# A second attention with one keys-and-values product and its layer norm on ScalarE, and experts that gather stored normed rows

## The chip, the cores and the metric

One core of a Trainium2 chip runs the kernel. The metric is the device time of the core in microseconds (us). The engines are PE (TensorE), DVE (VectorE), ACT (ScalarE), POOL (GpSimd) and SP (SyncE, which here only issues transfers). Each runs its own instructions strictly in the order written, and they wait for each other through semaphores.

## The reference, cut to what matters

Four layers act on `x` (16 tiles of 128 rows by 256, float32). The change touches the last two.

```python
x = x + tanh(g_xattn[0]) * L0_xattn(layernorm(x), ctx)     # stage A
x = x + tanh(g_ffn[0])   * L0_ffn(layernorm(x))            # stage B
x = x + tanh(g_xattn[1]) * L1_xattn(layernorm(x), ctx)     # stage C
x = x + tanh(g_ffn[1])   * L1_ffn(layernorm(x))            # routing and stage F

def L1_xattn(audio, video):                # per tile
    Q = elu(audio @ Wq.T + bq) + 1
    K = elu(video @ Wk.T + bk) + 1
    V = video @ Wv.T + bv
    KV = K.T @ V;  K_sum = K.sum(0)
    out = (Q @ KV) / (Q * K_sum + 1e-6) @ Wo.T + bo
    return layernorm(audio + out) * gamma + beta

def L1_ffn(x):                             # top-1 of 8 experts
    p = softmax(x @ w_gate + b_gate);  e = argmax(p)
    return (relu(x @ W1[e] + b1[e]) @ W2[e] + b2[e]) * max(p)
```

## The kernel before, in words

Each engine has one program, written as software pipelines. `pipeline(eng, tiles, depth, step, then=...)` calls `step(t, q, live)` for t = 0, 1, 2, ...; in step t the part marked `k in live` works on tile t-k, and `q` is the parity of t, which picks one of two buffers. Its `then` chain interleaves the last steps of a stage (its drain) with the first steps of the next: after drain step 17 of stage B come step 0 of stage C, drain step 18, step 1 of C, drain step 19, step 2 of C, on every engine (LAG_C = 1). The order inside a step is written by hand, and it is the order of each engine's queue.

Stage A (`step_a`) is the first attention, stage B (`step_b`) the first feed-forward layer with its product-key experts. Stage C (`step_c`) has eight parts per tile (depth 8). For tile s: DVE takes the layer-norm statistics (`ln_stats`), POOL raises the variance to -1/2 (`ln_rstd`, L350), DVE applies the norm (`ln_apply`, L345), POOL adds the output bias (L499), PE transposes (L1091), makes the queries (L1255), keys (a bias row, L1273, and L1275) and values (L1277), then the key-value product (L1286), the numerator (L1296) and the output product (L1264). DVE makes the denominator and its reciprocal (L721, L740), the quotient (L772) and the residual sum (L746); a second layer norm follows (statistics on DVE, `scale_and_shift` on POOL: L472, L473, L476, the norm on ACT, L1006), POOL multiplies by gamma and adds (L492, L494, L496). A third norm (`xn3`, ACT, L1054) feeds the router's logits (L1305, L777). PE's order in a step before: transposes, queries, output product, keys and values, key-value product, numerator, logits.

SP loads the context tile of step t once the keys of tile t-2 are made (L385), then one sixteenth of the experts' weights (L391), and stores `x` of a finished tile to the DRAM tensor `tokens` (L396). The weights lie where stage B's tables lay, so the first of them waits for stage B's last tile:

```python
if 1 in live:
    if isinstance(t, int):
        sp.wait_ge(b["x"], T)
```

In the queue of SP this stands ahead of the context load of step 2.

After stage C comes the routing: 128-row slots of tokens are formed for each expert, 23 slots in all (SLOTS). Stage F (`step_f`) then runs over the slots. POOL gathers a slot's rows of `x` from `tokens` (L514), DVE and POOL norm them (`ln_stats`, `ln_rstd`, `ln_apply`), PE transposes them (L1091), 32 matmul instructions give the hidden layer (L1343), ACT applies the bias and relu (L1077), 16 give the output (L1357), DVE adds b2 and, with the same rows gathered again (`rows_late`), forms the result, and POOL scatters it (L527). DVE also copies the expert's W1 into place (L882) and the transposed rows out of PSUM (L885). On POOL each gather stands behind `ln_rstd` of the slot before it.

Of the kernel before, what the change touches and what calls it, by code (L numbers as in the profile page):

```python
# [19 lines left out]
F32 = mybir.dt.float32  # L20
# [5 lines left out]
SCRATCH = 8704  # L26
# [52 lines left out]
def build(nc, x, ctxT, rows, cols, w0, wup, wdn, wq, keys, demb, uemb, wkv, wqc, woc,  # L79
# [13 lines left out]
    with ExitStack() as ctx:  # L93
        tokens = nc.dram_tensor("tokens", (T * P, D), F32, kind="Internal").ap()

# [99 lines left out]
        v_c, at3 = carve(region3, at3, 2, D + 1)  # L195
        k1, at3 = carve(region3, at3, 2, D)
# [4 lines left out]
        xn3, at3 = carve(region3, at3, 2, D)  # L201
        assert at3 <= SCRATCH
# [33 lines left out]
        rows_out, at3 = carve(region3, at3, 2, D)  # L236
        rows_late, at3 = carve(region3, at3, 2, D)
        below, at3 = carve(region3, at3, P)
# [49 lines left out]
        assert col == NR  # L288

# [27 lines left out]
        def sems(prefix, names):  # L317
# [5 lines left out]
        c = sems("c", "ones ve rstd xn ab xT xTs kv vb kex k1 kvm kvms qT qex q1 den deni "  # L323
                      "num ao oo r ve2 rstd2 shift2 n ga be x")
        d = sems("d", "below ve rstd shift xn xT xTs lg lgs sh ex oh same cnt rank hot seated tables sei kept iota ld_b ld_w")
        routing = sem("routing")
        f = sems("f", "ix il ve rstd xn xT xTs h w1 hTa y yb yo tok")
# [38 lines left out]
        def _(sp):  # L366
# [13 lines left out]
            def load_c(t, q, live):  # L380
# [21 lines left out]
        def _(pool):  # L402
# [75 lines left out]
            def step_c(t, q, live):  # L478
                if 0 in live:
# [3 lines left out]
                if 6 in live:  # L483
                    pool.wait_ge(d["ve"], t - 5)
                    scale_and_shift(rstd3[:, q:q + 1], shift3[:, q:q + 1], ve3[:, q:q + 1], mv3[:, q, 0:1],
                                    d["rstd"], d["shift"], t - 6)
                if 5 in live:
                    s, r = t - 5, 1 - q
# [3 lines left out]
                    pool.tensor_tensor(res[:, r], res[:, r], r_gamma, ALU.mult).then_inc(c["ga"], 1)  # L492
                    pool.wait_ge(c["ga"], s + 1)
                    pool.tensor_tensor(res[:, r], res[:, r], r_beta, ALU.add).then_inc(c["be"], 1)  # L494
                    pool.wait_ge(c["be"], s + 1)
                    pool.tensor_tensor(x_at(s), x_at(s), res[:, r], ALU.add).then_inc(c["x"], 1)  # L496
                if 0 in live:
                    pool.wait_ge(c["xn"], t + 1)
                    pool.tensor_tensor(audio[:, tile_of(t)].rearrange("p a d -> p (a d)"), xn[:, q], r_bo, ALU.add)\  # L499
                        .then_inc(c["ab"], 1)  # L500
                if 4 in live:
                    pool.wait_ge(c["ve2"], t - 3)
                    scale_and_shift(rstd2[:, q:q + 1], shift2[:, q:q + 1], ve2[:, q:q + 1], mv2[:, q, 0:1],
                                    c["rstd2"], c["shift2"], t - 4)
            pipeline(pool, T, 4, step_a, then=(5, step_b, LAG_B, (8, step_c, LAG_C, None)))


# [3 lines left out]
            pool.wait_ge(d["kept"], 16 * T)  # L511

            def gather(rows, index, q, done):
                pool.indirect_dma_start(out=rows[:, q], out_offset=None, in_=tokens,  # L514
# [898 lines left out]
```

## Time and profile before

| | |
|---|---|
| median of 3 runs | 699.88 us (699.45 to 700.69) |
| profiled execution | 700.13 us, of which the span from first to last instruction 698.1 us |
| busy over the span | PE 624.3 us (89%), DVE 514.1 (74%), POOL 445.9 (64%), ACT 323.8 (46%) |
| stage A, stage B | about 0 to 60 us, 60 to 364 us |
| stage C | about 344 to 489 us; its first steps lie between the last of B |
| routing | 489 to 507 us |
| stage F | 507 to 698 us |

The share of an engine is an average over stages with different limits. What sets the end of a stage is read from the chain of waits, which goes back from the last instruction to whatever released each step, and from the busy time inside that stage.

### The profile page before, as it was taken

What the parts mean: (1) busy time and instruction counts of PE and PEld (TensorE: products, weight loads), DVE (VectorE), ACT (ScalarE), POOL (GpSimd) and SP (SyncE); (2) the same over time, 40 slices, a digit from 0 to 9 for tenths busy, and PEclk for the clock granted to TensorE, in tenths of its full rate; (3) what the DMA queues carried; (4) which work ended last, traced back from release to release, by engine and by line L of the source; (5) the groups of instructions that cost most, each with busy time, mean ns of one, the idle gap of its engine ahead of it and who ended that gap; (6) DMA issues with size and microseconds to landing.
All of it is one profiled execution on the core that took longest, in us unless ns stands there. A gap on an engine that the chain in (4) does not pass through costs nothing.

```text
span 698.1 us, 13267 instructions
## 1 busy us (share of the span) xinstructions
PE 624.3 (89%) x3556; PEld 518.9 (74%) x3557; DVE 514.1 (74%) x1355; ACT 323.8 (46%) x702; POOL 445.9 (64%) x460
## 2 busy tenths in 40 slices
PE   5796879999999999998899999995559999999993
PEld 5693657777777777776688888883449999999992
DVE  2584899999999999999827999984734555554441
ACT  3473466666666666665435555553013323233230
POOL 2122697999999999999732767766034655556551
PEclk9997799999999999999999999996559999999998
DMA  6632000000000000000008565620101111211110
GB/s 228 256 98 75 0 2 0 1 2 1 0 0 0 0 0 0 0 0 1 0 5 320 163 214 162 206 95 29 62 18 49 52 60 44 62 37 54 51 35 9
DMA packets 19727, 41.72 MB, mean 60 GB/s; under 512 B 4013, under 2 KB 12206, under 8 KB 19056
## 3 DMA queue, kind: packets, MB, share of 16 engines
q1 hardware_dynamic: 14400, 26.24, 11.6%
q0 software_dynamic: 3312, 8.13, 4.1%
q10 hardware_dynamic: 1984, 6.98, 2.7%
q8 instruction: 14, 0.23, 0.1%
q14 instruction: 17, 0.14, 0.1%
HBM read 37.14 MB, written 5.11 MB: 61 GB/s over the span
## 4 chain that ended last, share of the span: by engine, by line
PE 46%; DVE 27%; issue 16%; DMA 7%; POOL 2%; DVEq 1%; ACT 1%; SPq 0%; POOLq 0%; ACTq 0%
PE bank L1357 9%; DVE kept_dots L604 8%; DVE region L609 6%; PE table_dots L1343 5%; DMA region<-tokens,index_in 4%; PE kept_dots L1343 4%; PE table_dots L1201 3%; PE bank L1091 2%; PE kept_dots L1275 2%; DMA ctxb<-in_ctxT 2%; PE bank L1131 2%; PE kept_dots L1277 2%; PE table_dots L1286 2%; PE bank L1255 2%; PE bank L1296 2%
## 5 line engine op out<-in xcount | busy, mean ns | idle before, releaser
L435 POOL TENSOR_TENSOR region<-region 128x1024 f32<-128x1024 f32 x64 | 124.8, 1962 | 13.1 <-PE bank L1161 13.1
L350 POOL TENSOR_TENSOR rstd<-ve,neg_half 128x1 f32<-128x1 f32 x55 | 30.7, 559 | 94.6 <-DVE ve L341 52.0
L443 POOL TENSOR_TENSOR region<-region 128x1088 f32<-128x1088 f32 x32 | 82.1, 2566 | 9.4 <-ACT region L949 9.4
L949 ACT ACTIVATE region<-region,rz 128x1088 f32<-128x1088 f32 x64 | 76.3, 1199 | 17.9 <-DVE region L609 10.4
L1357 PE MATMUL bank<-region 128*128 x368 | 83.4, 380 | 0.8 <-DVE region L865 0.8
L604 DVE SCALAR_TENSOR_TENSOR kept_dots<-region,table_dots 128x1024 f32<-128x1024 f32 x64 | 81.7, 1276 | 2.0 <-issue 1.8
L1152 PEld LDWEIGHTS bank<-xT,region 128*128 128x128 f32 x512 | 65.7, 202 | 16.5 <-ACT region L955 9.0
L609 DVE TENSOR_TENSOR region<-kept_dots,region 128x1024 f32<-128x1024 f32 x64 | 77.3, 1208 | 0.0
L1357 PEld LDWEIGHTS bank<-region 128*128 128x128 f32 x368 | 68.1, 190 | 9.5 <-issue 1.2
L514 POOL DMA_INDIRECT region<-tokens,index_in x23 | 35.5, 1543 | 61.5 <-DVE region L875 38.9
L1152 PE MATMUL bank<-xT,region 128*128 128x128 f32 x512 | 66.5, 286 | 7.9 <-ACT region L955 7.9
L1077 ACT ACTIVATE region<-table_dots,region 128x128 f32<-128x128 f32 x96 | 27.4, 368 | 86.5 <-PE table_dots L1343 86.5
L1144 PE MATMUL bank<-region 128*128 128x256 f32 x256 | 61.8, 385 | 2.1 <-DVE xs L702 2.1
L1201 PE MATMUL table_dots<-region,xT 128*128 128x512 f32 x128 | 59.2, 605 | 3.8 <-DVE kept_dots L604 2.6
L1168 PE MATMUL bank<-region 128*128 128x256 f32 x256 | 57.9, 379 | 0.0
L1144 PEld LDWEIGHTS bank<-region 128*128 128x128 f32 x256 | 47.1, 194 | 8.0 <-DVE xs L702 2.7
L1168 PEld LDWEIGHTS bank<-region 128*128 128x128 f32 x256 | 47.4, 190 | 5.8
L961 ACT ACTIVATE region<-bank 128x512 f32<-128x512 f32 x32 | 19.1, 596 | 69.1 <-PE bank L1161 69.1
L1077 ACT ACTIVATE region<-kept_dots,region 128x128 f32<-128x128 f32 x88 | 25.1, 368 | 52.1 <-PE kept_dots L1343 52.1
L1343 PEld LDWEIGHTS table_dots<-xT,region 128*128 128x128 f32 x384 | 47.5, 202 | 2.4 <-DVE xT L885 1.8
L1343 PE MATMUL table_dots<-xT,region 128*128 128x128 f32 x384 | 47.7, 285 | 1.4 <-DVE xT L885 1.4
L1201 PEld LDWEIGHTS table_dots<-region,xT 128*128 128x128 f32 x128 | 23.2, 191 | 30.5 <-issue 23.0
(200 smaller groups left out, 1359.9 us busy)
## 6 DMA issues: line engine op xcount, KB each, us to landing
region<-in_w SPq DMA_DIRECT2D x32, 512.0 KB, 4.8
ctxb<-in_ctxT SPq DMA_DIRECT2D x32, 128.0 KB, 2.1
xs<-in_x SPq DMA_DIRECT2D x16, 128.0 KB, 2.3
tokens<-xs SPq DMA_DIRECT2D x16, 128.0 KB, 4.4
region<-in_demb ACTq DMA_DIRECT2D x1, 1024.0 KB, 4.7
region<-in_wup ACTq DMA_DIRECT2D x1, 1024.0 KB, 7.2
region<-in_wdn ACTq DMA_DIRECT2D x1, 1024.0 KB, 8.7
region<-in_uemb ACTq DMA_DIRECT2D x1, 1024.0 KB, 11.1
```

Source lines behind the costliest of these rows:

```text
L435: pool.tensor_tensor(score[:, r, h, 0:HID].rearrange("p (a b) -> p a b", b=NK), simE[:, r, h, 0:NX].unsqueeze(2).to_broadcast([P, NX, NK]) ...
L443: pool.tensor_tensor(score[:, q, h + 1], score[:, q, h], score[:, q, h + 1], ALU.add)\
L604: dve.scalar_tensor_tensor(out=kept_dots[:, :], in0=score[:, r, h, 0:HID], scalar=top[:, r, h, TOP - 1:TOP], in1=table_dots[:, :], op0=ALU ...
L609: dve.tensor_tensor(score[:, r, h, 0:HID], kept_dots[:, :], score[:, r, h, 0:HID], ALU.mult)\
L949: act.activation(score[:, q, h], score[:, q, h], ACT.Silu, scale=rz[:, q, h:h + 1])\
L1077: last = act.activation(hTd[:, r, m * P:(m + 1) * P], banks[2 + 2 * r + g][:, (m % 4) * P:(m % 4 + 1) * P], ACT.Relu, bias=b1s[:, bass.ds( ...
L1144: last = pe.matmul(y_b, hT[:, r, m * P:(m + 1) * P], wdns[:, m], start=(m == 0), stop=False)
L1152: last = pe.matmul(up_b[:, m * P:(m + 1) * P], wups[:, k, (4 * g + m) * P:(4 * g + m + 1) * P], xT[:, q, k], start=(k == 0), stop=(k == KC ...
L1168: last = pe.matmul(y_b, pickT[:, q, m * P:(m + 1) * P], uembs[:, m], start=False, stop=(m == IC - 1))
L1201: last = pe.matmul(banks[2 + g], xT[:, q, k], dembs[:, k, g * BANK:(g + 1) * BANK], start=(k == 0), stop=(k == KC - 1))
L1343: last = pe.matmul(banks[2 + 2 * r + g][:, m * P:(m + 1) * P], w1_slot[r][:, k, (4 * g + m) * P:(4 * g + m + 1) * P], xT[:, r, k], start=( ...
L1357: last = pe.matmul(banks[6][:, 0:D], hTd[:, q, m * P:(m + 1) * P], w2s[:, bass.ds(e, 1), m].rearrange("p a n -> p (a n)"), start=(m == 0), ...
```

## The change

In stage C the keys and values come from one product 512 wide per half of the contraction (`wkvs[:, k]` whole), without the bias row; DVE adds both biases in one instruction 512 wide into a joint buffer `kv_c`, and ACT then takes exp and relu of the keys from there. The first norm of the stage goes from DVE's `ln_apply` to ACT (`Identity` with scale and shift), and POOL runs `scale_and_shift` for it where it ran `ln_rstd`. The stage has seven parts instead of eight, with a new order on every engine: keys and values stand first in PE's step and are made for tile t in step t, and PE's first transposes stand near the end of it. `xn3` is also stored to a new DRAM tensor `normed`; in stage F the gather for the hidden layer reads `normed`, so PE transposes the gathered rows as they are, and `ln_stats`, `ln_rstd` and `ln_apply` leave that stage. The gather then waits for the transposes of two slots back.

```diff
@@ load_c (SP)
                 if 7 in live:
                     sp.wait_ge(c["x"], t - 6)
                     sp.dma_start(tokens[bass.ds((t - 7) * P, P), :], x_at(t - 7)).then_inc(d["kept"], 16)
+                    sp.wait_ge(d["xn"], t - 6)
+                    sp.dma_start(normed[bass.ds((t - 7) * P, P), :], xn3[:, 1 - q]).then_inc(kept_n[1 - q], 16)
@@ step_c (POOL), new order: bias add, third norm, first norm, gamma and beta, second norm
+                if 1 in live:
+                    pool.wait_ge(c["xn"], t)
+                    pool.tensor_tensor(audio[:, tile_of(t - 1)].rearrange("p a d -> p (a d)"), xn[:, 1 - q], r_bo, ALU.add)\
+                        .then_inc(c["ab"], 1)
...
-                    ln_rstd(pool, q, t, c["ve"], c["rstd"])
+                    wait(pool, c["xn"], t - 1)
+                    pool.wait_ge(c["ve"], t + 1)
+                    scale_and_shift(rstd[:, q:q + 1], shift[:, q:q + 1], ve[:, q:q + 1], mv[:, q, 0:1],
+                                    c["rstd"], c["shift"], t)
@@ step_c (DVE)
-                    ln_apply(dve, xn[:, q], x_at(t), q, t, c["rstd"], c["xn"])
...
-                    dve.tensor_tensor(v_c[:, r, 0:D], banks[5][:, 0:D], r_bv, ALU.add).then_inc(c["vb"], 1)
+                if 0 in live:
+                    dve.wait_ge(c["kv"], t + 1)
+                    wait(dve, c["kvm"], t - 1)
+                    dve.tensor_tensor(kv_c[:, q, 0:2 * D], banks[1][:], r_bkv, ALU.add).then_inc(c["vb"], 1)
@@ step_c (ACT)
+                if 1 in live:
+                    s, r = t - 1, 1 - q
+                    act.wait_ge(c["vb"], s + 1)
+                    wait(act, c["k1"], s - 1)
+                    act.activation(kexp[:, r], kv_c[:, r, 0:D], ACT.Exp).then_inc(c["kx"], 1)
+                    act.wait_ge(c["kx"], s + 1)
+                    act.activation(kv_c[:, r, 0:D], kv_c[:, r, 0:D], ACT.Relu).then_inc(c["kex"], 1)
...
+                if 0 in live:
+                    if isinstance(t, int) and t < 2:
+                        act.wait_ge(b["xT"], T)
+                    held(act, c["shift"], 2 * t + 2)
+                    wait(act, c["xT"], t - 1)
+                    wait(act, c["ab"], t - 1)
+                    act.activation(xn[:, q], x_at(t), ACT.Identity, bias=shift[:, q:q + 1],
+                                   scale=rstd[:, q:q + 1]).then_inc(c["xn"], 1)
@@ step_c (PE), new order: keys and values, numerator, third transposes, queries, key-value product, logits, transposes, output
-                    pe.matmul(banks[4][:, 0:D], ones[0:1, :], r_bk[0:1], start=True, stop=False)
-                    for k in range(KC):
-                        pe.matmul(banks[4][:, 0:D], ctxb[:, r, k], wkvs[:, k, 0:D], start=False, stop=(k == KC - 1))
-                    for k in range(KC):
-                        last = pe.matmul(banks[5][:, 0:D], ctxb[:, r, k], wkvs[:, k, D:2 * D],
-                                         start=(k == 0), stop=(k == KC - 1))
...
+                if 0 in live:
+                    if isinstance(t, int) and t == 0:
+                        pe.wait_ge(ld_cw, 48)
+                        pe.wait_ge(b["ex"], T)
+                    pe.wait_ge(ld_cc[q], loads(t, q))
+                    wait(pe, c["vb"], t)
                     for k in range(KC):
+                        last = pe.matmul(banks[1][:], ctxb[:, q, k], wkvs[:, k], start=(k == 0), stop=(k == KC - 1))
                     last.then_inc(c["kv"], 1)
...
+                if 0 in live:
+                    if isinstance(t, int) and t == 0:
+                        pe.wait_ge(b["act2"], 2 * T)
+                    pe.wait_ge(c["xn"], t + 1)
+                    wait(pe, c["xTs"], t)
+                    transpose2(banks[6], xn[:, q], c["xT"])
@@ step_f (POOL)
-                if 1 in live:
-                    ln_rstd(pool, 1 - q, t - 1, f["ve"], f["rstd"])
                 if 0 in live:
                     held(pool, f["ix"], t + 1)
-                    held(pool, f["xn"], t - 1)
-                    gather(rows_in, index_in, q, ld_row)
+                    held(pool, f["xT"], t - 1)
+                    gather(rows_in, normed, index_in, q, ld_row)
@@ step_f (DVE)
-                if 1 in live:
-                    dve.wait_ge(ld_row[r], loads(u, r))
-                    ln_stats(dve, rows_in[:, r], r, u + 3 * T, f["ve"])
...
-                if 1 in live:
-                    ln_apply(dve, xn[:, r], rows_in[:, r], r, u, f["rstd"], f["xn"])
@@ step_f (PE)
-                    pe.wait_ge(f["xn"], t + 1)
+                    held(pe, ld_row[q], loads(t, q))
                     wait(pe, f["xTs"], t)
-                    transpose2(banks[0], xn[:, q], f["xT"])
+                    transpose2(banks[0], rows_in[:, q], f["xT"])
```

## Rows read from the trace of the kernel before

**Rows 1.** Stretches: us, busy PE, PEld, DVE, ACT, POOL; PEclk, DMA, GB/s.
```profile
...
397.00:461.00 64.00, 63.91 (x380) 53.83 (x380) 59.33 (x172) 36.90 (x113) 46.47 (x101) 1.00 0.58 188
527.00:672.60 145.60, 144.99 (x1001) 136.53 (x1001) 74.08 (x218) 45.59 (x161) 82.71 (x79) 1.00 0.18 51
...
```

**Rows 2.** Chain that ended last, 425 to 440 us: start, us, what.
```profile
...
424.77 0.62 PE kept_dots L1273 x2
425.39 1.06 PE kept_dots L1275 x4
426.46 0.86 PE kept_dots L1277 x4
...
429.08 0.35 PE bank L1305 x4
429.43 0.66 PE bank L1091 x4
...
431.84 0.62 PE kept_dots L1273 x2
...
```

**Rows 3.** The same chain in the second layer's loop.
```profile
...
92.78 1.73 PE bank L1212 x4
...
```

**Rows 4.** Groups by line, 404.19 to 453.67 us: busy, mean ns | idle before.
```profile
...
L472 POOL TENSOR_TENSOR rstd<-ve,neg_half 128x1 f32<-128x1 f32 x14 | 8.4, 597 | 0.0
...
L345 DVE TENSOR_SCALAR xn<-xs,mv,rstd 128x256 f32 x7 | 5.2, 744 | 0.0
L499 POOL TENSOR_TENSOR region<-xn,rowb 128x256 f32 x7 | 5.1, 727 | 0.0
...
L1054 ACT ACTIVATE region<-xs,shift,rstd 128x256 f32 x7 | 4.2, 602 | 0.0
...
L473 POOL TENSOR_TENSOR shift<-mv,minus_one 128x1 f32<-128x1 f32 x14 | 3.4, 240 | 0.0
...
L761 DVE TENSOR_TENSOR region<-kept_dots,rowb 128x256 f32<-128x256 f32 x7 | 2.8, 402 | 0.0
...
```

**Rows 5.** Groups by line, 60 to 345 us.
```profile
...
L675 DVE TENSOR_TENSOR region<-bank,max_b 128x512 f32<-128x512 f32 x16 | 10.8, 678 | 0.0
...
```

**Rows 6.** Groups by line, 500 to 698 us.
```profile
...
L345 DVE TENSOR_SCALAR xn<-region,mv,rstd 128x256 f32<-128x256 f32 x23 | 9.3, 406 | 2.1 <-POOL rstd L350 2.1
...
```

**Rows 7.** Timeline, 340 to 370 us: start, us, engine, line.
```profile
...
353.50 2.48 POOL L467 TENSOR_TENSOR region<-region 128x1088 f32<-128x1088 f32 x1
...
```

**Rows 8.** Chain that ended last, 340 to 375 us.
```profile
...
356.62 1.73 PE bank L1144 x8
...
365.89 4.52 DMA ctxb<-in_ctxT
...
```

**Rows 9.** PE's timeline, 16 to 26 us; idle before it in brackets.
```profile
...
21.35 1.19 PE L1131 MATMUL bank<-ctxb,region 128*128 128x128 f32 x8 [4.10 <-DMA ctxb<-in_ctxT]
...
```

**Rows 10.** Busy time by stretch, columns as in rows 1.
```profile
...
20.00:28.00 8.00, 6.04 (x35) 4.92 (x36) 3.17 (x13) 2.31 (x10) 0.55 (x1) 0.79 0.82 323
...
```

**Rows 11.** Timeline, 460 to 489.5 us.
```profile
...
460.11 0.69 PE L1273 MATMUL kept_dots<-rowb,ones 1*128 1x256 f32 x2
...
488.83 0.17 DVE L777 TENSOR_TENSOR logits<-bank,rowb 128x8 f32<-128x8 f32 x1 [3.95 <-PE bank L1305]
...
```

**Rows 12.** Timeline, 505 to 532 us.
```profile
...
510.57 0.43 DVE L337 BATCH_NORM_STATS2 stats<-region 128x6 f32<-128x256 f32 x1 [4.20 <-DMA region<-tokens,index_in]
...
512.76 0.66 PE L1091 MATMUL bank<-ident,xn 128*128 128x128 f32 x2 [7.20 <-DVE xn L345]
...
514.84 6.61 PE L1343 MATMUL table_dots<-xT,region 128*128 128x128 f32 x32 [1.42 <-DVE xT L885]
...
522.32 3.84 PE L1343 MATMUL kept_dots<-xT,region 128*128 128x128 f32 x32 [0.65 <-DVE xT L885]
...
526.93 3.62 PE L1357 MATMUL bank<-region 128*128 x16
...
```

**Rows 13.** PE's timeline, 660 to 675 us.
```profile
...
672.39 0.44 PE L1091 MATMUL bank<-ident,xn 128*128 128x128 f32 x2 [0.61 <-DVE xn L345]
...
```

More of the change, by code:

```diff
@@ L511, in _, with gather @@
             pool.wait_ge(d["kept"], 16 * T)
-            def gather(rows, index, q, done):
-                pool.indirect_dma_start(out=rows[:, q], out_offset=None, in_=tokens,
+            for q in range(2):
+                pool.wait_ge(kept_n[q], 8 * T)
+            def gather(rows, table, index, q, done):
+                pool.indirect_dma_start(out=rows[:, q], out_offset=None, in_=table,
                                         in_offset=bass.IndirectOffsetOnAxis(ap=index[:, q:q + 1], axis=0))\
@@ L1047, in step_c @@
                     for k in range(KC):
-                        last = act.activation(kvs[:, q, k], banks[2 + k][:, 0:D + 1], ACT.Copy)
+                        last = act.activation(kvs[:, r, k], banks[2 + k][:, 0:D + 1], ACT.Copy)
                     last.then_inc(c["kvms"], 1)
-                if 6 in live:
-                    s = t - 6
-                    held(act, d["shift"], 2 * s + 2)
-                    held(act, d["xT"], s - 1)
-                    act.activation(xn3[:, q], x_at(s), ACT.Identity, bias=shift3[:, q:q + 1],
-                                   scale=rstd3[:, q:q + 1]).then_inc(d["xn"], 1)
-            pipeline(act, T, 4, step_a, then=(5, step_b, LAG_B, (8, step_c, LAG_C, None)))
+            pipeline(act, T, 4, step_a, then=(5, step_b, LAG_B, (7, step_c, LAG_C, None)))
             act.wait_ge(d["lgs"], T)
@@ L1281, in step_c @@
                     s = t - 2
-                    pe.wait_ge(c["k1"], s + 1)
-                    pe.wait_ge(c["vb"], s + 1)
-                    wait(pe, c["kvms"], s)
-                    for k in range(KC):
-                        last = pe.matmul(banks[2 + k][:, 0:D + 1], k1[:, q, k * P:(k + 1) * P], v_c[:, q],
-                                         start=True, stop=True)
-                    last.then_inc(c["kvm"], 1)
-                if 3 in live:
-                    s, r = t - 3, 1 - q
                     pe.wait_ge(c["kvms"], s + 1)
@@ new lines, in step_c @@
+                if 1 in live:
+                    s, r = t - 1, 1 - q
+                    if isinstance(t, int) and t == 1:
+                        pe.wait_ge(b["zz"], HEADS * T)
+                        pe.wait_ge(b["pick"], HEADS * T)
+                        pe.wait_ge(b["tailz"], T)
+                        pe.wait_ge(c["ones"], 1)
+                    pe.wait_ge(c["xTs"], s + 1)
+                    wait(pe, c["qex"], s)
+                    for o in range(KC):
+                        for k in range(KC):
+                            last = pe.matmul(banks[4][:, o * P:(o + 1) * P], wqcs[:, k, o * P:(o + 1) * P], xT[:, r, k],
+                                             start=(k == 0), stop=(k == KC - 1))
+                    last.then_inc(c["qT"], 1)
+                    pe.wait_ge(c["k1"], s + 1)
+                    wait(pe, c["kvms"], s)
+                    for k in range(KC):
+                        last = pe.matmul(banks[2 + k][:, 0:D + 1], kv_c[:, r, k * P:(k + 1) * P], kv_c[:, r, D:2 * D + 1],
+                                         start=True, stop=True)
+                    last.then_inc(c["kvm"], 1)
@@ L1306, in step_c @@
                     last.then_inc(d["lg"], 1)
-            pipeline(pe, T, 4, step_a, then=(5, step_b, LAG_B, (8, step_c, LAG_C, None)))
+                if 0 in live:
+                    if isinstance(t, int) and t == 0:
+                        pe.wait_ge(b["act2"], 2 * T)
+                    pe.wait_ge(c["xn"], t + 1)
+                    wait(pe, c["xTs"], t)
+                    transpose2(banks[6], xn[:, q], c["xT"])
+                if 2 in live:
+                    s = t - 2
+                    if isinstance(t, int) and t == 2:
+                        pe.wait_ge(b["x"], T)
+                    pe.wait_ge(c["ao"], s + 1)
+                    wait(pe, c["r"], s)
+                    for k in range(KC):
+                        last = pe.matmul(banks[7][:, 0:D], den[:, q, k], wocs[:, k], start=(k == 0), stop=(k == KC - 1))
+                    last.then_inc(c["oo"], 1)
```

265 lines of the change are left out of this document (115 added, 150 removed).

## The prediction

> **What bounds the kernel now.** I read the busy time by stretch first. From 397 to 461 us, the steady part of stage C, PE is busy 63.91 of 64 us at full clock, DVE 59.33, POOL 46.47, ACT 36.90; from 527 to 672.6 us, most of stage F, PE is busy 144.99 of 145.6 [rows 1]. So in both stages PE alone sets the pace; what other engines give up pays only where PE waits: at the edges. The chain of waits then gives PE's share piece by piece. One step of stage C runs from one bias row (L1273) at 424.77 to the next at 431.84: 7.07 us, all of it PE [rows 2].
>
> **The change: the steady step of stage C.** PE loses the bias row, 0.62 us, and its products of 1.06 and 0.86 become four instructions 512 wide [rows 2]. Stage B has four such instructions with the same contraction in its similarity product: 1.73 us [rows 3]. So PE's step becomes 7.07 - 0.62 - 1.92 + 1.73 = 6.26 us. Bounds of this term: 1.73 is a full-clock row of the same shape, and nothing suggests less; if the merging gave nothing, the step would be 6.45.
>
> The other engines must keep up with 6.26. A step before is 7.07 of those 64 us, hence DVE 6.55 busy, POOL 5.13, ACT 4.08. DVE loses the norm, 0.74, and the 256-wide bias add, 0.40 [rows 4], and gains a 512-wide one from PSUM, 0.68 by stage B's row [rows 5]: 6.09. POOL gains the two small instructions of the shift, 0.24 each: 5.61. ACT gains one norm, 0.60 [rows 4]: 4.68. All lie below 6.26, DVE by only 0.17. Hand-offs: I laid one step out by the written orders, PE's keys and values at 0. They take 1.73, numerator, transposes and queries another 2.1, so the queries end at 3.8; ACT has their exps at 5.2, DVE can take them then, which puts its 512-wide add near 4.1 and needs it by 6.3; the first norm's statistics reach POOL, then ACT, which has it at about 4.1 of the same step, where PE wants it at 5.1. The smallest spare time I find is about 1 us, so I take 6.26. The new waits: ACT waits inside the pair exp, relu, for itself; that costs ACT a tenth and is hidden in its 1.5 us of spare time. SP now waits for `xn3` and behind that stand the next context and weight loads; `xn3` is ready just when PE releases the next context load, and that load is asked for 10 us before its use, so I cost it at nothing; if the cover failed it would show as PE waiting on the context DMA. The extra store is 128 KB per step; DMA share is 0.58 [rows 1], and one more small store on top of 1.3 MB does not fill it.
>
> A rule of the Trainium skill bears on DVE's term. The norm on DVE takes 744 ns in stage C [rows 4] and 406 in stage F [rows 6]: 338 ns of it is standing still. The page SBUF - State Buffer, section Who interferes with whom, says that such an instruction and one of POOL exclude each other for their whole length, that DVE instructions with two SBUF inputs do so too, and that issue order decides who blocks. By my sum the 338 ns vanish with the instruction; by the rule they may reappear on another pair. That is the first rival.
>
> **The start of stage C.** Here the new order costs time. In step 0 PE's transposes of tile 0 wait for DVE, POOL and ACT in turn, which delays stage B's drain step 18 by about half a microsecond; nothing later hangs on that. In step 1 they stand ahead of drain step 19 and need ACT's norm of tile 1. POOL is in stage B's last sum until 353.50 + 2.48 = 355.98 [rows 7]; then come the bias add 0.73 and rstd and shift, 0.60 + 0.24 + 0.23, and ACT's norm 0.60 [rows 4]: 358.4, transposes until 358.75. In the trace of before drain step 19 starts at 356.62 [rows 8]. So stage B's last tile is 2.15 us later, and with it SP's first weight load and the context of tile 2, which is asked for at 365.89 and takes 4.52 [rows 8]: it lands at 372.55 instead of 370.4. Before, PE had the queries and keys of tile 1 to make in that time and waited 0.4. In the new order keys and values of tile 2 stand first, everything before them is done, and PE idles from about 366.4 to 372.5.
>
> What follows a hole of that length the trace shows at the kernel's start: PE waits 4.10 us for a context load until 21.35 [rows 9], and over the 8 us from 20 to 28 the granted clock is 0.79 on average [rows 10], in other words at the lower of its levels, 1.2 GHz, for (1 - 0.79) x 2 x 8 = 3.4 us. Work done at half speed for 3.4 us costs 1.7. I add 1.7 (bounds: 0 if the clock stays up, 3.4 if it is down twice as long).
>
> From 372.5 on: step 2 and 3 lack the third transposes and the logits (0.33 and 0.35, [rows 2]), PE needs 5.6; in steps 4 and 5 DVE already has its full 6.09. So the keys of tile 6 start at 372.5 + 1.7 + 2 x 5.6 + 2 x 6.1 = 397.6, and those of tile 15, nine steps on, at 397.6 + 9 x 6.26 = 453.9. Before it was 460.11, and from there 28.72 us to the last logits at 488.83 [rows 11]. That drain is latency: statistics, POOL, ACT, POOL's three instructions, again statistics, POOL, ACT, PE. Its parts are the same; one step of eight falls away, but what sets it is the chain, so I take only 0.7 off for PE's shorter last steps (bounds: 0 and 3). Last logits at 453.9 + 28.0 = 481.9: stage C gives back 6.9 us. The routing behind it is untouched; the last store to `normed` lands under it.
>
> **Stage F.** The first slot's rows have landed at 510.57; before, statistics, rstd and norm lead to transposes at 512.76, and DVE's W1 copy, behind the norm in its queue, delays the first products to 514.84 [rows 12]. Without them DVE has copied W1 while the gather flies; transposes 0.66, copy 0.42 and hand-offs of 0.2 give 511.9. The products of slot 0 are in the low clock, 6.61 us, until 518.5. Slot 1's rows: the gather no longer stands behind `ln_rstd` on POOL, is issued right behind the first and lands under slot 0's products, so slot 1's start 0.87 after slot 0's as before, 519.4 (before 522.32), and take 3.84. The output product of slot 0 then starts at 523.3; before it was 526.93, and PE had stood still again after slot 1's products ended at 526.16 [rows 12]. Gain 3.6. From there PE has no idle time to win, except 0.6 us at 672.39, where the last slot's norm is late [rows 13]. The rest of what DVE and POOL give up there lies under PE's work and is worth nothing. Stage F: 4.2 us. Bounds: 2.1 (if only the norm's own latency goes, 510.57 to 512.76) and 5.
>
> **Sum.** 6.9 + 4.2 = 11.1. The profiled execution had a span of 698.1 and 700.13 in all; so 687.0 and 689.0, and against the median of the runs, 699.88, 688.8.
>
> **Rivals.**
> First, another engine sets stage C's step. For it: DVE has 0.17 us to spare, and the 338 ns of standing still may move to another pair; then DVE is at 6.43 busy, and before it was idle 0.5 per step. Against it: part of that idling was waiting for PE. Taken between 6.43 and 6.93, 6.65: 0.39 more over some ten steps, 3.9 us: 692.7.
> Second, the clock stays up, because PE's hole is shorter than worked out or falls otherwise: 1.7 less, 687.1. Against it speaks the start of the kernel [rows 10].
> Third, the order of the queues in stage C holds the step at 7.07 although PE has less to do: 9 x 0.81 = 7.3 lost, 696.1. Everything except DVE's load speaks against it.
> Fourth, slower than before: a ring. PE's transposes wait for ACT's norm, which waits in ACT's queue behind the third transposes' copy and for POOL's shift, which waits behind POOL's bias add, third norm and, a step earlier, gamma and beta, which wait for ACT. If that ring is late by d each step, PE waits d in about 13 steps. The gain of 11.1 is gone at d = 0.85, that is at a step of 7.1; at 7.4 the time is 704. I found 1 us of slack where it would have to be negative.
>
> **Chances.** Forecast 50% (its own range 687 to 691), first rival 25%, second 13%, third 6%, fourth 6%. The range from 685 to 694.5 takes in the first two rivals and the forecast, with the bounds of drain and clock, and leaves out the other two and the end of the first. About 0.2% (1.4 us) is what a measurement of this kernel can tell from no change. Faster 94%: the forecast and the first three rivals; same 2% and slower 4% from the fourth, whose mild form ends near no change.
>
> **What would show it.** Right: from one 512-wide keys-and-values product to the next 6.2 to 6.3 us between tiles 7 and 15, PE busy over 98% there; a wait of PE of some 6 us on the context DMA near 372 and a granted clock of 0.5 behind it; last logits near 482; the first output product of stage F 12.7 us after the first rows' landing instead of 16.4, and no wait of PE until the last slots. Wrong: DVE busy over 97% in stage C with PE waiting on the quotient or on the joint bias add (first rival); PE waiting on ACT's norm in every step (fourth); steps of 7 us (third). The prediction fails most easily in the start of stage C, where the stages interleave and I followed five queues, and in the tail of 28 us, which I only carried over.

## The result, and the profile after

The changed kernel takes 694.46 us (median of 6 runs, 692.3 to 696.58); the kernel before, run beside it on the same chip, 700.54 (6 runs). The ratio is 0.9915 with a 95% interval of 0.9892 to 0.9938: 4.3 to 7.6 us faster, some 6.0. The forecast of 688.8 said 11.1 faster; its sign was right and its size nearly twice the real one. The time lies at the upper end of the range, 1.8 us above the first rival's 692.7.

The profiled execution took 695.23 us, its span is 693.3. Before the two traces are compared, one thing has to be taken out. Stages A and B are the same code in both, yet the experts' product of stage B's tile 17 (L1168 before, L1189 after) starts at 339.62 us before and at 342.44 after. By 64 us the changed kernel is 2.7 us late and stays 2.8 late from there on, and its busy time by stretch shows what differs before that (us, busy PE, PEld, DVE, ACT, POOL; granted clock, DMA share, GB/s):

```profile
20.00:28.00 8.00, 5.85 (x27) 4.73 (x28) 3.09 (x12) 1.80 (x7) 0.55 (x1) 0.61 0.81 315
28.00:36.00 8.00, 8.00 (x51) 7.51 (x50) 4.58 (x17) 4.50 (x17) 1.09 (x2) 0.75 0.25 72
```

PE's clock was 0.61 and 0.75 there; in the trace of before it was 0.79 in the first of these stretches [rows 10] and 1.00 in the second. It varies from run to run whatever the kernel: over the other ten traces of this study the same product starts at 339.2 to 343.5 us, once at 346.2. So from here on I count from that product, or from stage C's first key-value product; positions "corrected" have 2.82 taken off.

**Stage C.** First the stretch at its start and the one of [rows 1], then the stretch of stage F, same columns:

```profile
366.00:397.00 31.00, 25.11 (x122) 18.63 (x121) 17.86 (x50) 12.52 (x36) 9.90 (x24) 0.89 0.67 226
397.00:461.00 64.00, 61.73 (x354) 48.85 (x354) 57.18 (x177) 46.04 (x129) 53.91 (x129) 1.00 0.72 222
527.00:672.60 145.60, 145.60 (x1009) 137.36 (x1008) 55.74 (x142) 45.61 (x160) 70.89 (x59) 1.00 0.18 50
```

PE, 63.91 of 64 busy before, now stands still for 2.3 us of them; POOL has risen from 46.47 to 53.91 [rows 1]. In the stretch of stage F PE is never idle. The start of stage C in the chain of waits (start us, us, what):

```profile
366.30 3.47 PE bank L1189 x16
...
369.79 0.49 DVE xs L712
370.31 0.35 SPq L394
...
370.70 0.43 SPq L394
...
371.24 4.37 DMA ctxb<-in_ctxT
```

and what PE made of it, in its timeline:

```profile
375.65 3.78 PE L1253 MATMUL bank<-region,ctxb 128*128 128x512 f32 x4 [5.89 <-DMA ctxb<-in_ctxT]
379.23 1.52 PE L1262 MATMUL kept_dots<-region 128*128 128x128 f32 x8
```

SP waits for stage B's last tile (DVE's L712), issues two weight loads ahead of the context, and the context lands 4.4 us later. PE is idle for 5.89 us, and its next product takes 3.78 us where each later one takes 1.88; over the 4.35 us from 375.65 to 380 the granted clock is 0.50, in other words 1.2 GHz. That is the hole and the clock behind it as forecast, and at the forecast place: 372.83 corrected, 372.5 forecast.

Then the steady part. PE's timeline from one key-value product to the next:

```profile
432.42 1.88 PE L1253 MATMUL bank<-region,ctxb 128*128 128x512 f32 x4
...
438.75 1.88 PE L1253 MATMUL bank<-region,ctxb 128*128 128x512 f32 x4
...
444.36 0.44 PE L1112 MATMUL bank<-ident,xn 128*128 128x128 f32 x2 [0.46 <-ACT xn L1057]
444.63 1.03 PE L1311 MATMUL bank<-region 128*128 128x256 f32 x4
445.50 1.88 PE L1253 MATMUL bank<-region,ctxb 128*128 128x512 f32 x4
```

The steps here are 6.33 and 6.75 us by turns (6.29 to 6.54 in the four before), not 6.26, and PE waits in the longer ones for ACT's norm. Whom ACT waits for stands in the waits from 400 to 460 us (total, times, longest):

```profile
ACT xn L1057 <- POOL shift L481: 11.6, 9, 1.6
DVE stats L784 <- POOL xs L509: 4.9, 10, 0.5
...
POOL rstd L477 <- DVE ve L736: 3.6, 9, 0.4
...
PE bank L1112 <- ACT xn L1057: 1.7, 4, 0.5
```

ACT and DVE wait for POOL, PE waits for it through ACT, and POOL waits for one other engine, 0.4 us in each step. POOL's timeline over a little more than one step:

```profile
438.79 0.55 POOL L477 TENSOR_TENSOR rstd<-ve,neg_half 128x1 f32<-128x1 f32 x1
439.30 0.45 POOL L478 TENSOR_TENSOR shift<-mv,minus_one 128x1 f32<-128x1 f32 x1
439.83 0.19 POOL L481 TENSOR_TENSOR shift<-shift,rstd 128x1 f32<-128x1 f32 x1
440.29 0.73 POOL L486 TENSOR_TENSOR region<-xn,rowb 128x256 f32 x1 [0.27 <-issue]
441.43 0.55 POOL L477 TENSOR_TENSOR rstd<-ve,neg_half 128x1 f32<-128x1 f32 x1 [0.42 <-DVE ve L736]
...
444.87 0.64 POOL L509 TENSOR_TENSOR xs<-xs,region 128x256 f32 x1 [0.19 <-POOL region L507]
445.47 0.55 POOL L477 TENSOR_TENSOR rstd<-ve,neg_half 128x1 f32<-128x1 f32 x1
```

From one L477 behind L509 to the next one, 438.79 to 445.47, are 6.68 us; POOL's thirteen instructions follow each other with 0.1 to 0.3 us between some of them, except for the 0.42. The wait is for `ve3`, the variance of the third layer norm, which DVE makes from the residual that POOL's L509 wrote. So POOL and DVE form a ring: L509, DVE's statistics L784, on its queue L788, L793, L798, L724, the two denominators L731, then L736, and back to POOL. What it does to the first norm stands on ACT:

```profile
443.71 0.60 ACT L1057 ACTIVATE xn<-xs,shift,rstd 128x256 f32 x1 [1.55 <-POOL shift L481]
```

The norm is ready at 444.31, 5.56 us after the product at 438.75; PE wanted it at 443.90, 5.15 after. DVE's part of the ring:

```profile
440.27 0.43 DVE L724 BATCH_NORM_STATS2 stats<-xs 128x6 f32 x1 [0.40 <-issue]
440.61 0.68 DVE L731 TENSOR_SCALAR region<-region 128x128 f32<-128x128 f32 x2
441.21 0.14 DVE L736 TENSOR_SCALAR ve<-mv 128x1 f32<-128x1 f32 x1
```

The two gaps named "issue", 0.27 us on POOL before L486 and 0.40 on DVE before L724, are waits for nothing that the trace shows. From 425 us on they stand together in every second step (at 427.2, 440.3 and 453.4), always in one of 6.75 us and never in one of 6.33. The pipeline's loop body holds two steps, which fits one such gap per pass. What the engines do in them is not known.

The last key-value product of the loop starts at 458.57 (455.75 corrected, forecast 453.9), the last logits come 29.63 us later at 488.20 (485.38 corrected, forecast 481.9; [rows 11]). Corrected, stage C gave back 3.45 us, not 6.9.

**Stage F.** PE's timeline at its start:

```profile
511.10 0.66 PE L1112 MATMUL bank<-ident,region 128*128 128x128 f32 x2 [6.17 <-DMA region<-normed,index_in]
512.27 5.95 PE L1349 MATMUL table_dots<-xT,region 128*128 128x128 f32 x32 [0.52 <-DVE xT L900]
...
518.96 3.84 PE L1349 MATMUL kept_dots<-xT,region 128*128 128x128 f32 x32 [0.52 <-DVE xT L900]
...
522.85 3.62 PE L1363 MATMUL bank<-region 128*128 x16
```

From the first gather's issue (506.86; before 507.37) to the first output product (L1363) it takes 15.99 us, before 19.56 [rows 12]: 3.57 less. From there to the end of the span 170.45 against 171.17: 0.72 less. Together 4.29; the forecast said 3.6 and 0.6. Inside the 15.99 two parts differ from the forecast. The first transposes start 4.24 us after the gather's issue, where the forecast took the 3.20 of before: POOL's first gather instruction takes 2.06 us instead of 1.23.

```profile
506.86 2.06 POOL L526 DMA_INDIRECT region<-normed,index_in  x1 [18.13 <-issue]
```

And from slot 0's products to slot 1's it takes 6.69 us, not 7.5. The one is 1.04 longer, the other 0.81 shorter.

### The profile page after: what moved, and what is told of

The parts are those of the page before. It is cut to its first block, busy times and chain, and to the rows that moved or that the text cites. A ratio compares the mean times of both kernels' runs of the same rounds, so it can differ in the third digit from the quotient of the medians.

```text
span 693.3 us, 13033 instructions
## 1 busy us (share of the span) xinstructions
PE 615.6 (89%) x3460; PEld 505.5 (73%) x3461; DVE 482.9 (70%) x1247; ACT 333.7 (48%) x718; POOL 439.0 (63%) x469
## 4 chain that ended last, share of the span: by engine, by line
PE 40%; DVE 27%; issue 15%; POOL 10%; DMA 3%; ACT 1%; DVEq 1%; POOLq 0%; SPq 0%; ACTq 0%
PE bank L1363 12%; DVE kept_dots L614 8%; PE table_dots L1349 7%; PE kept_dots L1349 6%; DVE region L619 5%; PE table_dots L1222 3%; POOL rstd L477 3%; PE bank L1152 2%; DMA ctxb<-in_ctxT 2%; PE bank L1112 2%; POOL region L507 1%; DVE region L693 1%; POOL xs L509 1%; DVE max_b L678 1%; POOL region L505 1%
## 5 line engine op out<-in xcount | busy, mean ns | idle before, releaser
L526 POOL DMA_INDIRECT region<-normed,index_in x23 | 35.4, 1541 | 85.4 <-DVE region L890 59.9
L1363 PE MATMUL bank<-region 128*128 x368 | 83.3, 380 | 0.8 <-DVE region L882 0.8
L1363 PEld LDWEIGHTS bank<-region 128*128 128x128 f32 x368 | 68.2, 190 | 9.5 <-issue 1.2
L477 POOL TENSOR_TENSOR rstd<-ve,neg_half 128x1 f32<-128x1 f32 x64 | 35.6, 556 | 46.4 <-DVE ve L749 20.8
L882 DVE TENSOR_TENSOR region<-bank,region 128x256 f32<-128x256 f32 x23 | 9.8, 425 | 76.8 <-PE bank L1363 76.8
L1189 PE MATMUL bank<-region 128*128 128x256 f32 x256 | 57.9, 379 | 0.0
L1189 PEld LDWEIGHTS bank<-region 128*128 128x128 f32 x256 | 47.4, 190 | 5.8
```

Source lines behind the costliest of these rows:

```text
L477: pool.tensor_tensor(scale, ve, neg_half[:, :], ALU.pow).then_inc(scaled, 1)
L1189: last = pe.matmul(y_b, pickT[:, q, m * P:(m + 1) * P], uembs[:, m], start=False, stop=(m == IC - 1))
L1363: last = pe.matmul(banks[6][:, 0:D], hTd[:, q, m * P:(m + 1) * P], w2s[:, bass.ds(e, 1), m].rearrange("p a n -> p (a n)"), start=(m == 0), ...
```

## Experiments

Each was timed beside the kernel before, whose median in these three sets was 700.71 to 701.07. Times of different sets are therefore compared by their ratios to the kernel before; where less than 2 us matter, by positions in the trace. My theory going in: the start of stage C went as forecast, and what fell short is the step, set by POOL's instructions and the ring with DVE. The prediction's own rival was DVE's load.

**Do the two halves add?** Only the attention half; of stage F all is as before, and no normed rows are stored:

```
-                    sp.wait_ge(d["xn"], t - 6)
-                    sp.dma_start(normed[bass.ds((t - 7) * P, P), :], xn3[:, 1 - q]).then_inc(kept_n[1 - q], 16)
...
-                    gather(rows_in, normed, index_in, q, ld_row)
+                    held(pool, f["xn"], t - 1)
+                    gather(rows_in, index_in, q, ld_row)
```

> Only the attention half of the change; the experts gather token rows and norm them as in the kernel before. Theory (two separate gains that add): the steps of stage C go as in the changed kernel (mean 6.5 us instead of 7.07), the last logits come at the same place within 1 us, and the last stage takes about 4.3 us longer than in the changed kernel: 697.5 to 700 us. Rival (the extra store of normed rows or its waits slow stage C in the changed kernel): steps here come out at 6.26 to 6.35 us and the last logits 2 to 3 us earlier than in the changed kernel.

Measured 697.27 us, ratio 0.9942 [0.9921, 0.9963]. The steps are those of the changed kernel (6.29, 6.37, 6.54, 6.35, then 6.75 and 6.33 by turns), from the first key-value product to the last logits 142.84 us against 142.30, and the last stage takes 190.22 against 186.44. So the additional store costs stage C nothing that shows. The time is a little under the expected 697.5 to 700, as the last stage is longer by 3.8 us and not 4.3.

Only the experts' half, the mirror image: the attention of before, with the store of `xn3` and the gathers from `normed` added.

> Only the experts' half of the change: stage C's arithmetic as before, with the store of the normed rows added, and the experts gather these. Theory (two separate gains that add): the last stage is about 4.3 us shorter than before, stage C keeps its 7.07 us step, about 696 us (695 to 697). Rival (the normed store hinders stage C, or the gather of normed rows comes no earlier since it now waits for the stores): within 1 us of the kernel before, 699 to 701 us.

Measured 697.58 us, ratio 0.9945 [0.9926, 0.9963]. The last stage takes 186.61 us against 190.73 before, 4.12 less; the steps stay at 7.07. The time lies a little above the expected 695 to 697. The halves' ratios give 4.1 and 3.9 us, in sum 7.9 against the 6.0 of both together, and the intervals, 1.3 to 1.6 us to each side, cover that difference. By the traces they add: stage F gives 4.12 alone and 4.29 in both; from stage B's tile 17 to the last logits it is 146.29 us with the attention half alone and 145.76 with both, 149.21 before.

**Is the hole real, and what does it cost?** SP loads the contexts of tiles 2 and 3 before the weight loads that wait for stage B's end:

```
-                if 0 in live:
+                if 0 in live and not (isinstance(t, int) and t in (2, 3)):
...
+                if isinstance(t, int) and t == 1:
+                    for n in (2, 3):
+                        sp.wait_ge(c["kv"], n - 1)
+                        sp.dma_start(ctxb[:, n % 2], ctxT[tile_of(n)].rearrange("a p k n -> (a p) k n"))\
+                          .then_inc(ld_cc[n % 2], 16)
```

> The changed kernel with one thing moved: SP issues the context loads of tiles 2 and 3 before the loads that wait for the last stage-B tile, so PE needn't stand idle for 5.9 us at 370 us. Theory (the hole is SP's order, and it costs at stage C's start both the wait and the half-clocked products behind it): the third key-value product starts about 4 to 6 us earlier, the granted clock between 366 and 397 us stays near 1.0, and as POOL sets every later step at about 6.5 us, the lead is handed on: 687 to 691 us. Rival (the hole is slack: PE would wait there for something else, the weights or the kv sums): the third product starts within 2 us of where it did and the time stays at 693 to 696 us.

Measured 687.4 us, ratio 0.9794 [0.9768, 0.982]. Its stretch from 366 to 397 us, and PE's timeline:

```profile
366.00:397.00 31.00, 30.65 (x168) 23.92 (x167) 24.79 (x67) 17.04 (x49) 16.11 (x39) 1.00 0.73 264
```
```profile
370.70 1.88 PE L1258 MATMUL bank<-region,ctxb 128*128 128x512 f32 x4
```

The third key-value product starts 23.70 us after the first, not 29.75, at full clock. The lead reaches the end of the stage: from the first to the sixteenth product 104.53 us against 112.67, 8.14 less, while the later steps are the 6.33 and 6.75 of before. The theory holds: the hole and what follows it cost 8.1 us, more than the forecast gave to all of stage C's gain.

How much of it is the clock? Here the hole stays, but PE fills it with seven products whose result nothing uses:

```
+                    if isinstance(t, int) and t == 2:
+                        pe.wait_ge(c["vb"], 2)
+                        for _ in range(7):
+                            pe.matmul(banks[1][:], wkvs[:, 0, 0:P], wkvs[:, 0], start=True, stop=True)
```

> The changed kernel with seven added 512-column products on PE, whose result is not used, in the hole at 370 us while PE waits for the context of tile 2. The hole stays, the clock should not fall. Theory (the fall of the clock behind the hole costs 1.7 to 1.9 us by itself, since the third key-value product then runs at half speed): the third key-value product takes 1.9 instead of 3.8 us and the time is 1 to 2.5 us under the changed kernel's, 692 to 693.5 us. Rival (the time behind the hole is set by another engine's chain, so half-clocked products cost nothing): within 0.7 us of the changed kernel's.

Measured 691.3 us, ratio 0.986 [0.9832, 0.9887]. PE's timeline:

```profile
367.89 6.17 PE L1253 MATMUL bank<-region 128*128 128x512 f32 x14
374.41 1.98 PE L1257 MATMUL bank<-region,ctxb 128*128 128x512 f32 x4 [0.35 <-DMA ctxb<-in_ctxT]
376.23 1.05 PE L1266 MATMUL kept_dots<-region 128*128 128x128 f32 x8
```

The context comes 30.22 us after the first product, 0.47 later than it did, and the product takes 1.98 instead of 3.78. From the first to the sixteenth product it is 110.98 us: 1.69 less than in the changed kernel, and 1.70 at the last logits. That is net of the later context. From the third product, behind the hole, to the sixteenth it takes 80.76 us against 82.92, so the low clock costs 2.2 us, where the forecast had 1.7. The hole's end moves by itself from run to run: two runs without the added products (only the attention half, and half the reciprocal below) have the third product at 30.13 and 30.10 us, and from there to the sixteenth 83.13 and 82.64, which puts the clock's cost at 1.9 to 2.4. With the 5.9 us of idling it makes the 8.1 of the run before. The time is under the expected 692 to 693.5, and the ratio makes it 3.9 us better than the changed kernel's; the trace has no more than 1.7 of that in stage C.

**What sets the step?** First the ring. DVE's `ve3` moves to the front of its step, behind the first statistics (L724) and ahead of the denominators:

```
                     dve.bn_stats(stats[:, q, :], x_at(t)).then_inc(ln_bn, 1)
+                if 5 in live:
+                    s, r = t - 5, 1 - q
+                    dve.wait_ge(ln3_ag, s + 1)
+                    dve.tensor_scalar(ve3[:, r:r + 1], mv3[:, r, 1:2], EPS_LN, None, ALU.add).then_inc(d["ve"], 1)
...
-                if 5 in live:
-                    s, r = t - 5, 1 - q
-                    dve.wait_ge(ln3_ag, s + 1)
-                    dve.tensor_scalar(ve3[:, r:r + 1], mv3[:, r, 1:2], EPS_LN, None, ALU.add).then_inc(d["ve"], 1)
```

> The changed kernel with VectorE's add of epsilon for the third layer norm (ve3) issued at the head of its step, ahead of the denominators. Theory (POOL is the engine that sets the step of stage C; in each step it stands 0.4 us waiting for ve3 after its bias add, because ve3 is queued behind the denominators, which themselves are held up while POOL writes): POOL's wait goes, the steps of tiles 6 to 15 fall from a mean of 6.5 to 6.2 to 6.35 us, kv(15) comes 1.5 to 3 us earlier, 691 to 693.5 us. Rival (PE or VectorE sets the step, POOL's waits are slack): steps stay at 6.45 to 6.55 and the time within 1 us of the changed kernel's.

Measured 690.97 us, ratio 0.9859 [0.9829, 0.9889]. The steps are 6.07 six times and 6.32 to 6.35 three times; from the first to the sixteenth product 2.65 us less. PE's busy time goes to 52.98 of 53 us in the stretch 397 to 450. POOL's wait for `ve3` is gone; the three long steps are the ones with the gaps named "issue". Nothing was taken from any engine's load here, only the place of a 0.14 us instruction.

Then POOL's load: without the add of beta in the second attention's closing norm (the result lacks + beta).

```
-                    pool.tensor_tensor(res[:, q], res[:, q], r_beta, ALU.add).then_inc(c["be"], 1)
-                    pool.wait_ge(c["be"], s + 1)
```

> The changed kernel without POOL's add of beta in the second attention's closing norm; the + beta is left out of the result. It takes one POOL instruction of 0.64 us and a hand-off of 0.1 us out of every step and nothing from any other engine. Theory (POOL's instructions and its waits set stage C's step): the steps of tiles 6 to 15 fall from a mean of 6.5 to PE's own 6.05 to 6.15 us, the time is 3 to 5 us under the changed kernel's, 689 to 691.5 us. Rival (VectorE or PE sets the step, POOL's ring is slack): steps stay within 0.1 us of 6.5 and the time within 1 us.

Measured 686.62 us, ratio 0.9788 [0.9759, 0.9816], better than either theory said. Its stretch, and the same stretch of the changed kernel below it:

```profile
397.00:450.00 53.00, 53.00 (x315) 42.61 (x314) 50.61 (x158) 40.06 (x115) 41.17 (x108) 1.00 0.76 242
```
```profile
397.00:450.00 53.00, 51.28 (x297) 40.85 (x297) 47.70 (x144) 37.28 (x104) 44.86 (x109) 1.00 0.72 221
```

All nine steps from the seventh product to the sixteenth are 6.07 us and PE is never idle. The wait for `ve3` is still there (3.5 us in nine times), but now it is slack, and so are the gaps named "issue", which are still there too. What I had not counted is the tail: 27.21 us from the sixteenth product to the last logits instead of 29.63. POOL works the last tiles off one by one there, and each lost one add.

And DVE's load: its reciprocal, the longest instruction of the step, on one of the two halves only (half of the denominators aren't inverted).

```
-                dve.reciprocal(den[:, q], den[:, q]).then_inc(c["deni"], 1)
+                dve.reciprocal(den[:, q, 0], den[:, q, 0]).then_inc(c["deni"], 1)
```

> The changed kernel with VectorE's reciprocal of the denominators in stage C on one of its two 128-column halves only; the other half isn't inverted. It takes about 0.85 us of the 5.8 us that VectorE is busy in each step, behind the ve3 for which POOL waits, and nothing from POOL or PE. Theory (POOL sets the step, VectorE has slack): the steps of tiles 6 to 15 stay within 0.1 us of the mean of 6.5, VectorE only waits longer for POOL; within 1.2 us of the changed kernel's time, 693 to 695.5 us. Rival (the prediction's: VectorE sets the step, as its busy time of 5.8 us and its stalls add up to it): the steps fall to PE's 6.07 us and the time by 4 us or more, 688 to 690.5 us.

Measured 694.25 us, ratio 0.9901 [0.9873, 0.9928]. The stretch, DVE's group, and the longest wait of the waits from 400 to 450 us:

```profile
397.00:450.00 53.00, 51.30 (x295) 41.02 (x296) 40.09 (x144) 38.62 (x111) 44.84 (x107) 1.00 0.71 224
```
```profile
L758 DVE RECIPROCAL region<-region 128x128 f32<-128x128 f32 x8 | 7.5, 940 | 0.0
```
```profile
DVE stats L784 <- POOL xs L509: 10.4, 8, 1.3
```

DVE is busy 40.09 us instead of 47.70, and the steps are, within 0.01 us, those of the changed kernel (6.29, 6.37, 6.54, 6.35, then 6.76 and 6.33 by turns). It only waits longer for POOL, 1.3 us each time. DVE's load is out as a cause; only the part of its queue between POOL's L509 and `ve3` counts.

**Both repairs together**, the early contexts and the early `ve3`:

> The two moves together: the context loads of tiles 2 and 3 ahead of the waiting loads, and ve3 ahead of the denominators. Theory (two separate costs, the hole once and 0.35 us in each step): the two gains add, 10 to 11 us under the changed kernel: 683 to 685.5 us, with steps of 6.1 to 6.2 us. Rival (one gain hides in the other, since POOL has a backlog either way): 686 to 687.5 us.

Measured 681.83 us, ratio 0.9733 [0.9704, 0.9763]. From the first to the sixteenth product 101.73 us against 112.67: 10.94 less, of the 8.14 and 2.65 of the single moves, so they add; the time is under the expected 683 to 685.5. This beats both kernels, by 18.7 us and by about 12.7.

**A lighter POOL.** On top of both, each layer norm's shift in one POOL instruction instead of two, first in stages B and C:

```
-                pool.tensor_tensor(shift, mean, minus_one[:, :], ALU.mult).then_inc(shifted, 1)
                 pool.wait_ge(scaled, s + 1)
-                pool.wait_ge(shifted, 2 * s + 1)
-                pool.tensor_tensor(shift, shift, scale, ALU.mult).then_inc(shifted, 1)
+                pool.tensor_scalar(shift, mean, scale, -1.0, ALU.mult, ALU.mult).then_inc(shifted, 2)
```

> The two moves, and the negation and the product of the layer norms' shift made one POOL instruction instead of two, in stages B and C. Theory (with the two moves POOL still holds back every second step of stage C by 0.25 us): all steps fall to PE's 6.07 us, about 1 us less than with the two moves alone in stage C, and up to 1 us more in the tail: 682 to 684 us. Rival (PE is the bound after the two moves): the same as with the two moves, within 0.7 us.

Measured 684.53 us, ratio 0.9755 [0.9724, 0.9786]. The time lies above the expected 682 to 684. Stage C did as expected: all nine steps are 6.07 us, and from the first product to the last logits it is 129.61 us against 130.88. But in the profiled execution stage B's tile 17 was at its experts only at 346.17 us, against 339.88, and its clock between 80 and 120 us was low. So the same in stage C alone:

> The two moves together, and the shift of the three layer norms in one POOL instruction instead of two in stage C alone; stage B as in the changed kernel. Theory (the one-instruction shift helps stage C by 1 us, and what it cost in the former run lay at stage B's start, between 80 and 120 us): steps of 6.07 us throughout, 680.5 to 682.5 us, 0 to 1.5 us under the two moves alone. Rival (it costs nothing in stage B either and that run's start was chance): also 680.5 to 682.5 us, but then the stretch 80 to 120 us is no faster here than there.

Measured 683.85 us, ratio 0.9747 [0.9717, 0.9777]; five runs, from 680.63, the fastest of this study, to 685.03, and the median above the expected 680.5 to 682.5. The stretch 80 to 100 us, first with the short form in both stages, then in stage C alone:

```profile
80.00:100.00 20.00, 14.26 (x47) 8.91 (x46) 16.79 (x35) 9.62 (x11) 13.15 (x8) 0.66 0.00 1
```
```profile
80.00:100.00 20.00, 11.73 (x55) 8.35 (x54) 19.42 (x46) 12.13 (x14) 16.81 (x13) 0.91 0.00 1
```

Stage C from the first product to the last logits takes 129.58 us, 1.3 less than with the two moves alone. In the median that 1.3 doesn't show: the three kernels' ratios, 0.9733, 0.9755 and 0.9747, aren't told apart by their intervals. The clock of 0.66 at stage B's start is the lowest of all the traces in this stretch, but the others vary there too: five of them, none with the short form, have 0.74 and six have 0.91. One trace doesn't tell a cost from chance, and that stays open.

## Why the prediction was wrong in size

**PE alone sets the pace: true before, not after.** The prediction compared busy times per step with 6.26 and found POOL at 5.61. The trace has POOL at 53.91 of 64 us, which is 5.47 of a step of 6.49, so the busy time was right within 0.14. But a step of POOL is not its busy time: the 0.42 us for `ve3` and the gaps of 0.1 to 0.3 between its small instructions, many of which wait for the one before, make up the rest, and in every second step the gap named "issue". Without the wait for `ve3` the steps come to 6.16 on average; without one instruction of 0.64 they come to 6.07.

**"The smallest spare time I find is about 1 us, so I take 6.26".** This is the step that failed. The forecast had ACT's norm ready 4.1 us after the step's first product and PE wanting it at 5.1. PE did want it at 5.15, but it was ready at 5.56 in the step shown. The layout by hand followed PE, ACT and the first norm; it did not follow the third norm, whose variance stands in DVE's queue behind the denominators, and POOL's queue is in order, so all that is behind that wait (the first norm's shift among it) is late. It had no gap at the loop's edge either. The step's mean from the seventh to the sixteenth product is 6.49, which makes nine times 0.23, or 2.1 us. The corrected position of the last product is 1.85 behind the forecast.

**PE's step of 6.26** was itself too high. Where POOL lets it, PE needs 6.07: beside the pieces reckoned with, the logits went from 0.52 to 0.36 from their start to the next instruction, and the product L1264, now L1311, from 0.96 to 0.87. So against what PE could do the step is 0.42 too long.

**The tail, "so I take only 0.7 off", 28.0.** It got longer instead, from 28.72 to 29.63: 1.63 us beyond the forecast. It was right that this is latency and not PE. But most of the chain there is POOL's, which works the last tiles off one by one, 4.1 us each, and enters the tail late by its backlog of the steps before; the forecast carried the time over from a kernel in which POOL had no backlog. The 16.6 us up to the last logits are the same in both traces, POOL's 4.1 us per tile among them (from 472.25 before, from 471.61 after); the 0.9 us arise ahead of that. That POOL sets it is shown by the runs that relieve POOL: the run without beta takes 27.21, the one with `ve3` early 29.14, the one with the short shift 28.59. These two terms, 1.85 and 1.63, are the 3.5 us that stage C fell short by.

**The start of stage C.** The hole was worked out right: idle 5.89 (forecast about 6), the product at 372.8 corrected (372.5). The seventh product at 397.3 (397.6) is partly luck. The low clock cost 2.2 and not 1.7, and the four steps behind the hole, forecast at 23.4 us without it, take 22.25 where the clock stays up. The prediction costed the hole as a price of the new order and took it as given; moving two loads removes it, for 8.1 us.

**Stage F.** Right in size: 3.57 and 0.72 against 3.6 and 0.6, and 4.1 in the run that has this half alone. The mechanism is right too, the norm and the wait for W1's copy are gone. But that 3.6 came out so closely is luck: the first rows came 1.04 us later after their gather's issue than reckoned, and slot 0's products took 0.81 less.

**The rivals.** The first was right about the outcome, another engine sets the step. Its price of 3.9 us is near the 3.5 of the trace by chance: it was for steps of 6.65, and those of 6.49 make 2.1 of it, the rest is the tail. It named the wrong engine: it argued from DVE's 0.17 us to spare, but DVE is busy 57.18 of 64 us, 5.80 per step and not 6.09, and with 0.85 us less in it nothing moves. The fourth came nearest to the mechanism, at a chance of 6%: it named POOL's three norms and their order, and the wait that it describes is there in a mild form, 0.46 in every second step where the turning point was 0.85 in each. The second and third fell. Stage C's 3.45 and stage F's 4.29 make 7.7 in the traces; the timed runs say 4.3 to 7.6. Against the medians' 6.0 some 1.7 us are missing. In the profiled pair 2.8 went the other way in the first 64 us; whether that is where the medians lose it too is not shown.

## What to carry to other kernels

When an edit takes work off the bound engine, reckon the next engine's step not by its busy time but by its queue written out in order, with every wait that stands in front of something urgent. A small instruction that another engine waits for belongs at the head of its queue: moving one of 0.14 us was worth 2.65 us over the stage. And when the reckoning finds a hole in the bound engine, as it did here, look at once for the load behind it in the issuing queue: the 5.9 us wait was two transfers queued behind others that nobody needed yet.

## What the runs showed of the hardware

POOL's one-column instruction L478 takes 0.19 to 0.25 us in most places and 0.45 beside DVE's L784 and L788, as at 439.30 above; DVE's pair of denominators took 0.68 us beside POOL's L486, and its instructions range from 270 to 751 ns. This is in line with the Trainium skill, SBUF - State Buffer, section Who interferes with whom, by which a DVE instruction with two SBUF inputs, and some single-input ones in a fast mode, exclude a POOL instruction that reads SBUF. No run here takes the one away to see the other, so that is read and not shown.

Seven products in a hole of 5.9 us kept the granted clock at 1.00 (without them 0.89 over 366 to 397 us, PE's next product 3.78 us instead of 1.98): what PE does in a wait is worth 2.2 us behind it, though its result is used by nothing.

POOL's first gather instruction from `normed` takes 2.06 us and its rows land 3.9 to 4.1 us after its start in nine traces, 1.24 and 3.16 in the last run above, where it starts 20.3 us after POOL's last work instead of 18.1. From `tokens` it is 1.23 and 3.2. Why is not shown.
